# A two-layer CIN kernel gets a new prologue: transfers in one queue, native rest for four blocks, five native blocks

**Profile.** One profiled execution on the slowest core, in us unless ns is written; L12 is line 12 of the kernel. 1 busy time (PEld: TensorE's weight loads), 2 busy tenths in 40 slices (PEclk: granted clock), 3 DMA queues, 4 the chain that ended last, 5 costly groups with the idle time before them and its releaser, 6 DMA issues.

```text
span 992.8 us, 14653 instructions
## 1 busy us (share of the span) xinstructions
PE 956.9 (96%) x3648; PEld 687.2 (69%) x3648; DVE 915.5 (92%) x594; ACT 831.8 (84%) x1811; POOL 908.7 (92%) x287
## 2 busy tenths in 40 slices
PE   4599999999999999999999999999999999999998
PEld 1366777767777677776777677776777777777775
DVE  2679999989999899999999899998999999999997
ACT  2488888989988899888998898898898988988874
POOL 1499999999999899998999899998999999999932
PEclk8799999999999999999999999999999999999999
DMA  9889888879889798988979888897978979887750
GB/s 259 246 233 291 242 237 261 256 199 284 233 235 264 214 253 252 253 227 241 256 219 275 233 230 257 236 247 237 257 223 254 259 219 262 256 230 222 211 132 11
DMA packets 129777, 233.47 MB, mean 235 GB/s; under 512 B 15352, under 2 KB 16760, under 8 KB 129592
## 3 DMA queue, kind: packets, MB, share of 16 engines
q1 hardware_dynamic: 128344, 231.86, 83.4%
q10 hardware_dynamic: 1376, 1.05, 0.4%
HBM read 161.09 MB, written 0.39 MB: 163 GB/s over the span
## 4 chain that ended last, share of the span: by engine, by line
PE 83%; ACT 3%; POOL 3%; DMA 3%; issue 3%; SPq 2%; DVE 2%; ACTq 0%; POOLq 0%; DVEq 0%
PE y L559 21%; PE y L573 19%; PE y L542 11%; PE y L580 10%; PE y L566 10%; PE y L545 5%; PE y L586 5%; DMA rot<-x_rows 2%; PE y L516 1%; POOL rot L287 1%; ACT unused L368 1%; POOL al L296 1%; ACT bh L383 1%; DMA eo<-rl 1%; DVE zb L482 1%
## 5 line engine op out<-in xcount | busy, mean ns | idle before, releaser
L296 POOL TENSOR_TENSOR al<-za,ah 128x1024 fp32r<-128x1024 f32 x128 | 306.9, 2397 | 41.0 <-ACT ah L389 41.0
L487 DVE TENSOR_TENSOR bl<-zb,bh 128x1024 fp32r<-128x1024 f32 x256 | 300.4, 1215 | 30.8 <-ACT bh L383 30.5
L482 DVE TENSOR_TENSOR zb<-xb,hid 128x2048 f32<-128x2048 f32 x128 | 294.3, 2300 | 20.9 <-DMA hid<-y0r 7.8
L287 POOL TENSOR_TENSOR rot<-x,rot 128x2048 f32<-128x2048 f32 x62 | 286.9, 4627 | 10.8 <-DMA rot<-x_rows 10.8
L482 DVE TENSOR_TENSOR za<-xb,hid 128x2048 f32<-128x2048 f32 x128 | 291.9, 2280 | 0.0
L292 POOL TENSOR_TENSOR sql<-rot,sqh 128x2048 fp32r<-128x2048 f32 x61 | 283.9, 4654 | 0.2
L383 ACT ACTIVATE bh<-zb 128x1024 fp32r<-128x1024 f32 x256 | 246.3, 1013 | 24.4 <-PE y L566 12.6
L573 PE MATMUL y<-za,w1n 128*128 128x512 f32 x512 | 240.6, 592 | 0.0
L559 PE MATMUL y<-bh,w1h 128*128 128x512 f32 x512 | 202.2, 395 | 13.6 <-ACT bh L383 13.4
L559 PE MATMUL y<-bh,w1l 128*128 128x512 f32 x512 | 201.6, 394 | 0.0
L354 ACT ACTIVATE sqh<-rot 128x1024 fp32r<-128x1024 f32 x122 | 122.5, 1053 | 49.0 <-POOL rot L287 48.5
(11 more groups left out here) (39 smaller groups left out, 892.2 us busy)
## 6 DMA issues: line engine op xcount, KB each, us to landing
rot<-x_rows SPq DMA_DIRECT2D x256, 256.0 KB, 4.1
xbs<-x_rows SPq DMA_DIRECT2D x256, 256.0 KB, 5.0
hid<-y0r SPq DMA_DIRECT2D x256, 256.0 KB, 4.2
x<-x_rows SPq DMA_DIRECT2D x64, 256.0 KB, 4.3
eo<-rl SPq DMA_DIRECT2D x32, 128.0 KB, 5.7
xa<-x_rows SPq DMA_DIRECT2D x30, 128.0 KB, 4.7
xm<-x_rows SPq DMA_DIRECT2D x30, 128.0 KB, 4.7
za<-w_tiles SPq DMA_DIRECT2D x1, 1024.0 KB, 11.5
```

Source lines behind the costliest of these rows:

```text
L287: nc.gpsimd.tensor_tensor(rot[:, m % 2], x4[:, m % 2, :].unsqueeze(1).broadcast_to([P, 4, C]), rot[:, m % 2], ALU.mult).then_inc(s_sq, 1)
L296: nc.gpsimd.tensor_tensor(al[:, v // 2], za[:, v // 2, 2:4], ah[:, v // 2], ALU.subtract).then_inc(s_al, 1)
L482: nc.vector.tensor_tensor(to, fields, hid8[:, b % 2], ALU.mult).then_inc(s_m, 1)
L487: nc.vector.tensor_tensor(bl[:, v // 2, k], zb[:, k], bh[:, v // 2, k], ALU.subtract).then_inc(s_bl, 1)
```

**Old kernel.**

- median of 3 runs: 996.19 us (994.66 to 998.21)
- profiled execution, its own time: 994.56 us
- its span: 992.8 us
- busy: PE, DVE, ACT, POOL: 956.9, 915.5, 831.8, 908.7 us
- DMA, mean over the span: 235 GB/s, 233.47 MB
- first split matmul of layer 1: 41.17 us

**Reference program.**

```python
# x: (512, 32, 64); w0: (128, 1024), w1: (128, 2048)
hidden = x
for i, (w, b) in enumerate(zip(weights, biases)):
    size = w.shape[0]
    z = jnp.einsum('bhd,bfd->bhfd', hidden, x).reshape(B, hidden.shape[1] * F, D)
    y = jnp.einsum('bcd,oc->bod', z, w) + b[None, :, None]
    y = jax.nn.relu(y)
    if i != n_layers - 1:
        hidden, direct = (y[:, :size // 2, :], y[:, size // 2:, :])
    else:
        direct = y
    finals.append(direct)
return jnp.concatenate(finals, axis=1).sum(-1)
```

**Patch.** The rest of the first four blocks is one native matmul of `rs` (the sum of the two weights, now laid out with zero rows by the host) with `xa`, in half-tiles of 64 partitions, and the eight copies that assembled `wr` are gone. The first rest loads go from ScalarE's queue to SyncE's, and the transfers of SyncE are put in another order. Five blocks instead of three have native layer 0 squares. `xa` and `xm` have two buffers, the copies of block 1's and block 2's relu are elsewhere in the order of ScalarE, and TensorE does seven plus seven matmuls on zeros instead of six.

```diff
-NATIVE0 = 3
+NATIVE0 = 5
-WARM_UP = 6
-FIRST, BODY, TRIPS = 3, 8, 6
+WARM_UP = 7, 7
+FIRST, BODY, TRIPS = 4, 8, 6
...
         def y0_of(n):
-            return y[:, (n - 1) % 2, :]
+            return y[:, 1 if n == 1 else (n - 1) % 2, :]
...
+            def load_first_rest(i):
+                for to, row in ((xa, 0), (xm, 16)):
+                    rows = bass.AP(x_rows.tensor, x_rows.offset + row * N, [[N, F], [C, 2], [1, N - C]])
+                    sp.dma_start(to[2 * F * i:2 * F * (i + 1), 0, :], rows[:, :, 2 * i * C:(2 * i + 1) * C]
+                                 ).then_inc(s_first_xa_in[i], 16)
...
             load(0, 0)
-            for raw, w in ((ra, w0_near), (rb, w0_far)):
-                rows = bass.AP(w.tensor, w.offset + 512 * P, [[0, KK], [P, F], [1, P]])
-                sp.dma_start(raw, rows).then_inc(s_wr_in, 16)
+            sp.dma_start(za[:, 1, 2, :], w_rest).then_inc(s_wr_in, 16)
+            load_first_rest(0)
+            load_fields(0, 0, (0,))
             sp.dma_start(bias0[:, :], b0).then_inc(s_b_in, 16)
             sp.dma_start(bias1[:, :], b1).then_inc(s_b_in, 16)
-            load_fields(0, 0)
             sp.dma_start(za[:, 0].rearrange("p k c -> p (k c)"), w1_tiles).then_inc(s_w1_in, 16)
             load(1, 0)
-            def put_wr():
...
-                            sp.dma_start(wr[row:row + F - 1:2, k, :].bitcast(F32),
-                                         w[0:16, :].bitcast(F32)).then_inc(s_wr_put[k], 16)
-            put_wr()
-            copy_rest(0, 0)
+            copy_y0(0, 0)
+            load_fields(0, 0, (1,))
+            load(2, 0)
+            load_first_rest(1)
+            load_fields(1, 0)
+            copy_y0(1, 0)
+            load(3, 0)
             load_rest(1, 0)
-            load_fields(1, 0)
...
+            first_rest(0)            # GpSimd
+            low_a(0, 1, 0)
+            square(2, 0)
+            low_a(0, 3, 0)
+            first_rest(1)
+            square(3, 0)
+            low_a(1, 1, 0)
+            rest(1, 0)
+            low_a(1, 3, 0)
+            square(4, 0)
+            rest_low(1, 0)
...
-            rest_high(0, 0)
+            fields(0, 0, 0)          # ScalarE, before the split of w1
+            relu0(0, 0)
...
             def rest_terms(n, past):
-                if n < 2:
-                    pe.wait_ge(s_wr_put[n], 64)
+                if n < GROUP:
+                    row = 2 * F * (n // 2)
+                    pe.wait_ge(s_wr_sum, 1)
+                    pe.wait_ge(s_rest, 2 * (n // 2 + 1))
+                    nc.tensor.matmul(y0_of(n), rs[row:row + F, n % 2, :], xa[row:row + F, 0, :],
+                                     start=False, stop=True).then_inc(s_y0, 1)
+                    return
...
             def iteration(b, past):
                 n = b + AHEAD
+                if b in (-2, -1):
+                    layer0(n, 0)
+                    if n == 0:
+                        keep_warm(1)
...
                 whole(b, 3, past)
+                if b == 0:
+                    layer0(2, 0)
                 high_a(b, 3, past)
```

More of the change, by code:

```diff
@@ L30, with cin_kernel @@
 AHEAD, SQ_AHEAD = 2, 3
-NATIVE0 = 3
+NATIVE0 = 5
 SQUARES_DVE = 2
-WARM_UP = 6
-FIRST, BODY, TRIPS = 3, 8, 6
-def cin_kernel(nc: bass.Bass, x_rows, w0_near, w0_far, w1_tiles, b0, b1, out):
+WARM_UP = 7, 7
+FIRST, BODY, TRIPS = 4, 8, 6
+def cin_kernel(nc: bass.Bass, x_rows, w0_near, w0_far, w_rest, w1_tiles, b0, b1, out):
     N = x_rows.shape[1]
@@ L101, in cin_kernel @@
         s_hid_in = [sem("s_hid_in0"), sem("s_hid_in1")]
[L102 to L103 removed]
+        s_first_xbs_in, s_xbs_in = sem("s_first_xbs_in"), [sem("s_xbs_in0"), sem("s_xbs_in1")]
+        s_first_xa_in, s_xa_in = [sem("s_first_xa_in0"), sem("s_first_xa_in1")], sem("s_xa_in")
         s_eo_in = [sem(f"s_eo_in{i}") for i in range(4)]
@@ L135, in rot_landed, with xbs_landed, rl_done @@
             return landed(4, n, past) - 32 * (n % 2 == 0)
+        def xbs_landed(n, past):
+            return landed(UNITS, n, past) - 32 * (n % 2 == 0)
         def eo_landed(n, past):
-            return 16 * (n // 8 + 1) + 2 * past
+            return 16 * ((n - GROUP) // 8 + 1) + 2 * past
+        def rl_done(g, past):
+            return GROUP * g + past
         def fields_done(b, pair, past):
@@ L188, in load, with load_fields @@
                     load_rot(n, j, past, s_first_rot_in if n == 0 and j < 2 else s_rot_in[n % 2])
-            def load_fields(n, past):
+            def load_fields(n, past, pairs=(0, 1)):
                 if n >= 2:
                     sp.wait_ge(s_xb, fields_done(n - 2, 1, past))
-                for v in range(UNITS):
+                for v in range(2 * pairs[0], 2 * pairs[-1] + 2):
                     rows = bass.AP(x_rows.tensor, x_rows.offset + G * v * N, [[0, H], [N, G], [1, N]])
-                    sp.dma_start(xbs[:, n % 2, v, :], rows[:, :, cols_of(n, past)]).then_inc(s_xbs_in[n % 2], 16)
+                    s_in = s_first_xbs_in if n == 0 and v < 2 else s_xbs_in[n % 2]
+                    sp.dma_start(xbs[:, n % 2, v, :], rows[:, :, cols_of(n, past)]).then_inc(s_in, 16)
+            def load_first_rest(i):
[3 more added lines that the diff above has]
+                                 ).then_inc(s_first_xa_in[i], 16)
             def load_rest(g, past):
-                if g >= 1:
-                    sp.wait_ge(s_rl, GROUP * g + past)
+                if g == 2:
+                    sp.wait_ge(s_y0, GROUP)
                 for to, row in ((xa, 0), (xm, 16)):
@@ L202, in load_rest @@
                     for i in range(2):
-                        sp.dma_start(to[2 * F * i:2 * F * (i + 1), :], rows[:, :, cols_of(GROUP * g + 2 * i, past)]
+                        sp.dma_start(to[2 * F * i:2 * F * (i + 1), g % 2, :], rows[:, :, cols_of(GROUP * g + 2 * i, past)]
                                      ).then_inc(s_xa_in, 16)
             def copy_rest(g, past):
-                if g < 1 or g == GROUPS - 1:
-                    sp.wait_ge(s_rl, GROUP * (g + 1))
+                sp.wait_ge(s_rl, rl_done(g, past))
                 for i in range(2):
@@ L254, in iteration @@
                     load_fields(b + 2, past)
-                if b % GROUP == 0 and 2 <= b // GROUP + 2 < GROUPS:
+                if b % GROUP == 0 and 2 <= b // GROUP + 1 < GROUPS:
+                    copy_rest(b // GROUP + 1, past)
+                if b % GROUP == 0 and 3 <= b // GROUP + 2 < GROUPS:
                     load_rest(b // GROUP + 2, past)
-                if b % GROUP == 0 and 1 <= b // GROUP + 1 < GROUPS:
-                    copy_rest(b // GROUP + 1, past)
-                if 0 <= n <= LAST:
+                if 2 <= n <= LAST:
                     copy_y0(n, past)
-                if n == 0:
-                    load(2, 0)
-                if 3 <= m + 2 <= LAST:
+                if b == 0:
+                    load(4, 0)
+                if b == 1:
+                    copy_rest(1, 0)
+                    load_rest(2, 0)
+                if 5 <= m + 2 <= LAST:
                     load(m + 2, past)
@@ L275, in _, with first_rest @@
         def _(pool):
+            def first_rest(i):
+                rows = slice(2 * F * i, 2 * F * (i + 1))
+                pool.wait_ge(s_first_xa_in[i], 32)
+                if i == 1:
+                    pool.wait_ge(s_al, 2)
+                nc.gpsimd.tensor_tensor(xa[rows, 0, :], xa[rows, 0, :], xm[rows, 0, :], ALU.mult).then_inc(s_rest, 2)
+                pool.wait_ge(s_rest, 2 * (i + 1))
             def rest(g, past):
-                pool.wait_ge(s_xa_in, 64 * (g + 1) + 16 * past)
-                nc.gpsimd.tensor_tensor(xa[:, :], xa[:, :], xm[:, :], ALU.mult).then_inc(s_rest, GROUP)
+                pool.wait_ge(s_xa_in, 64 * g + 16 * past)
+                nc.gpsimd.tensor_tensor(xa[:, g % 2, :], xa[:, g % 2, :], xm[:, g % 2, :], ALU.mult).then_inc(s_rest, GROUP)
             def rest_low(g, past):
-                pool.wait_ge(s_rh, GROUP * (g + 1) + past)
-                nc.gpsimd.tensor_tensor(rl[:, :], xa[:, :], eo[:, g % 2, 0, :], ALU.subtract).then_inc(s_rl, GROUP)
+                pool.wait_ge(s_rh, rl_done(g, past))
+                nc.gpsimd.tensor_tensor(rl[:, :], xa[:, g % 2, :], eo[:, g % 2, 0, :], ALU.subtract).then_inc(s_rl, GROUP)
             def square(m, past):
@@ L296, in low_a @@
                 nc.gpsimd.tensor_tensor(al[:, v // 2], za[:, v // 2, 2:4], ah[:, v // 2], ALU.subtract).then_inc(s_al, 1)
-            rest(0, 0)
-            rest_low(0, 0)
+            first_rest(0)
[9 more added lines that the diff above has]
+            rest_low(1, 0)
             def iteration(b, past):
                 m = b + SQ_AHEAD
-                if b >= 1:
+                if b < 2:
+                    return
+                if b >= 3:
                     low_a(b - 1, 3, past)
-                if SQUARES_DVE <= m <= LAST:
+                if b >= 3 and m <= LAST:
                     square(m, past)
-                if b >= 0:
```

(115 more changed lines are left out.)

21 lines of the change are left out of this document (6 added, 15 removed).

**Estimate beforehand.** TensorE was taken as 99% busy from about 100 us, so only the prologue could move: 12 to 13 us won at block 1, two native blocks under 1 us each; 996 minus about 11.5 gave 984.7 us, range 980 to 991.

**Effect.** Change in run time: -0.91%.

| | before | changed |
|---|---|---|
| median, first set | 996.14 us (4 runs) | 986.47 us (4 runs, 986.01 to 990.15) |
| ratio | | 0.9909, 95% interval 0.9894 to 0.9924 |
| the same change again, other chip | 995.59 us (19 runs) | 986.78 us (4 runs), ratio 0.9919, 0.9902 to 0.9935 |
| profiled execution, its span | 994.56, 992.8 us | 990.15, 988.3 us |

The change makes the kernel 9.7 us faster, 8.8 us in the second set.

A forecast was written before the change was run, and what follows sets the result against it.

The forecast's parts named there:

- The chain that held block 0: Prologue, block 0's last term: without both copy steps its relu starts at 17 us, 11 us before the old 28.39 us.
- The start of layer 1: Prologue: layer 1 starts at 28 to 29 us instead of 41.17, block 1 at 47 to 49 instead of 60.77.
- two copy steps: Block 0's prologue: eight issues of copies assembling wr (15.3 to 20.4 us) and the 6.96 us copy of the low rest.
- the order of the queues as a risk only: SyncE's single queue might hold back block 1's copies or block 2's load; part of the about 1002 us case, slower 0.04.
- The rest of the run is the same work at the same rate, so the gain should reach the end.: After the prologue: nothing of the early gain is lost, so the end comes at 996 minus about 11.5 us.
- The native blocks: Two more native blocks take two 4.6 us subtractions from GpSimd and cost TensorE under 1 us each.

**Why the prediction was right, and where it missed.**

The forecast was 984.7 us with 980 to 991, and the change measured 986.5 us, 9.7 us faster. The main cause is the early start of layer 1: block 0's last term no longer waits for the assembled weight and the copy of its low part. Layer 1 starts at 26.3 us instead of 41.2 us. With copies of the same number and size put back ahead of that term and all else as changed, the kernel took 995.3 us, the old time. These copies held back other work in two queues as well, so the size is that of both. And the main cause acts only with the new queue orders: with the native rest alone in the old kernel the time was 996.5 us, and with only GpSimd's squares put back ahead of block 0's and block 1's low parts in the changed kernel it was 1008.3 us.

- **The chain that held block 0.** I read from the chain of waits that eight issues and a 6.96 us copy stood ahead of the last term, and that relu could start at 17 us without them. Right: it started at 14.2 us.
- **The start of layer 1.** Put at 28 to 29 us by the bytes ahead of block 0's copies; measured 26.3 and, in a second trace, 27.6 us. At 10 to 20 us the transfers moved 338 GB/s where I had put 297 (which wasn't the busiest early stretch of the old kernel either: it moved 305 GB/s at 30 to 40 us). Block 1 was put at 47 to 49 us, by 12 MB to be moved up to its copies, and started at 44.0 us, 45.2 us in the second trace. The sizes of the transfers add up to 10.5 MB; 12 MB are reached only with block 3's load, which is issued behind block 1's copies. And the copies were not what block 1 waited for: VectorE's product of them started at 37.7 us, and TensorE was busy with block 0's layer 1 and block 2's layer 0 without a wait from 33.1 to 44.0 us.
- **What the gain needs.** The prediction named two copy steps and treated the order of the queues as a risk only. That step is incomplete. With the native rest alone SyncE's queue stands still for 12 us after block 1's copies, until block 2's layer 0 is done (10.4 us in the old kernel), and the transfers move 60 GB/s at 40 to 50 us; its lead of 4.6 us at block 1 is gone at block 2, where VectorE waits 4.6 us for hid copies that are issued behind that stand. With the new transfer order but GpSimd's old order, block 0's low part stands behind a square whose rows come later now, and TensorE waits for it: 5.3 us in the old kernel with native rest and new order (1003.9 us), 16.0 us in the changed kernel with GpSimd's squares put back ahead (1008.3 us).
- **"The rest of the run is the same work at the same rate, so the gain should reach the end."** This step failed. The lead at the start of layer 1 was 16.7 us at block 1 and 9.5 us at block 3, 15.6 and 9.1 us in a second trace. From layer 1's start to the end of the span the old kernel takes 951.6 us (992.8 minus 41.17), the changed one 956.1 us in the second trace (983.7 minus 27.56). Three things take it. One is transfers: the old kernel's had room at 40 to 60 us (shares of 0.66 and 0.56), the changed one runs them at 1.06 to 1.07 from 20 to 50 us, and at 69 to 74 us GpSimd waits 4 to 5 us for the `xm` of blocks 8 to 11, whose product stands ahead of block 5's low square and block 2's low part. With 3.7 MB less to move for blocks 2 to 5 the time was 981.2 us, and the lead between blocks 1 and 9 fell by 3.3 us instead of 7.0. The second is the native layer 0 of blocks 3 and 4, about 2.4 us. The third is the new order itself: in block 2 ScalarE waits 6.4 to 6.6 us for GpSimd's square of block 5, with a high part behind it that layer 1 needs, and with fewer transfers TensorE still waits 1.4 us for it. With the two copy steps put back, and so a start 9.3 us later, block 2 lost 5.5 us all the same. That the total came near the forecast is partly luck, two errors in opposite directions: 3 to 4 us too little won at block 1 (12 to 13 us forecast, 16.7 and 15.6 us measured), and no loss after it.
- **The native blocks.** I had put TensorE's cost under 1 us for each of the two. For the squares that is right: 3.6 us instead of 2.8 us. Left out was the native rest: block 3's layer 0 with it took 4.6 us (49.40 to 53.98 us) instead of 3.0 us. I had also written that GpSimd has no more slack than TensorE; over 200 to 900 us it was idle 12.3 us and TensorE 5.9 us, so it has more. Their relief of GpSimd was no gain by itself: with the native rest and the new transfer order, five native blocks took 1002.8 us and three took 1003.9 us, with intervals that overlap.
- **The clock.** Without the seven filler matmuls before block 1's layer 0, TensorE does nothing for 6.55 us ahead of it and it then runs at the half level (granted clock 0.64 at 20 to 30 us against 1.00), and layer 1 starts 1.3 to 2.5 us later; the time was 988.5 us, within the noise of the changed kernel.

The Trainium skill has in "TensorE: Matmul & The Clock Gate", section "Architectural detail: the array is 16× 32×32, not 1× 128×128", that the queues of ScalarE and VectorE are strict FIFO, and GpSimd's strict FIFO in each of its Q7 cores. The traces agree: with GpSimd's squares first, a low part whose input TensorE had used itself at 31.4 us started at 47.4 us. In "DMA: Bandwidth & Descriptors", section "Issuing engines are not separate DMA queues", it says that another issuing queue saves only the time to issue. The traces fit that: at 10 to 20 us the changed kernel, with the first rest loads on SyncE's queue, moved 338 GB/s at a share of 1.03, and the old kernel with the native rest alone, with those loads still on ScalarE's queue, 325 GB/s at 1.05.

Open: the old transfer order was not put back into the changed kernel by itself, and neither were three native blocks. The first is shown only from the other side, by the old kernel with the native rest. For the second it is argued, and wasn't tried, that ScalarE and GpSimd would wait for each other: the high part of block 3's square would stand in ScalarE's queue ahead of the high part of block 0 that GpSimd has to work before that square. The change also takes away the wait of block 0's layer 1 for block 1's relu, and this wasn't put back alone. Nor was GpSimd's square of block 5 moved, so what its place costs is read from the waits and not from a time.

**What to carry to other kernels.**

In a pipelined prologue, the removal of the longest chain is worth what the next queue lets through: list for each in-order queue what stands between "ready" and "needed", and move loads and the engine work that consumes them in the same edit. An earlier start also starts the data demand earlier, so a lead is only kept as far as the transfers, and the in-order queues behind them, have free time after the start; read the DMA share and the waits of the first blocks, not of the whole span. When parts of a change are tried one by one, a part that gives nothing, or costs, can still be one without which the whole gives nothing.

**What the runs showed that I had not expected.**

- The same move of transfers that the change contains cost 6 us in the old GpSimd order (7.0 us over the kernel before on the same chip, where the native rest alone was 0.9 us over it), and GpSimd's squares at their old place ahead of the low parts cost about 21 us in the new transfer order. The parts are far from additive.
- Two executions of one kernel differed by 4.6 us (990.15 and 985.52 us) through late transfers in one stretch near 111 to 130 us; the blocks after block 9 kept their distance. One of the eight timed executions of the changed kernel is that long, and a trace of the kernel without the second filler (991.29 us) shows the same late transfers. A single trace would have led me to explain a loss that most executions don't have.
- In both kernels every eighth block takes about 1.4 us more: in the changed one layer 1's start goes from 205.95 to 222.02 us across the end of a loop trip, 16.07 us where most blocks take 14.66 us. The change doesn't touch it, and it wasn't examined.
